# Edge rows copied to PSUM by ScalarE, message turning moved into the branch of unsorted batches, index copies and a fill placed earlier

### Which function is being tuned?

```python
h = relu(layernorm(x))
# layer 0
msg  = relu(h[src] + edge_attr)                    # per edge
aggr = segment_sum(msg, dst)
x = x + relu(((1 + eps) * h + aggr) @ W01 + b01) @ W02 + b02
# layer 1
h = relu(layernorm(x))
bf  = ssp(ssp(exp(-128 * (dist - mu) ** 2) @ W11 + b11) @ W12 + b12)   # ssp = softplus - log 2
msg = h[src] * edge_attr * bf * cut(dist)
x = x + ssp(segment_prod(msg, dst) @ W13 + b13)
```

### What does the change do?

ScalarE copies each batch's edge rows from SBUF to `bank[5]` in PSUM, and VectorE's sum reads them there; the buffer of edge rows is released for it by that copy. TensorE no longer turns the messages of every batch into `bank[5]`: the branch of unsorted batches turns them itself on VectorE. Since `bank[5]` also takes part in the table computation, ScalarE waits for its end (`bad_read`) ahead of `edges_0`. The first four index copies stand ahead of the tables in both layers, with the table of source indices loaded first. GpSimd's fill of `acc` with ones is cut into 25 parts, each made when the product of its group has been computed.

```diff
@@ sync, edges_0
-                    wait(sp, added, b - 3)
+                    wait(sp, e_copied, b - 3)
                     wait(sp, e_turned, b - 3)
                     sp.dma_start(eb[r][:], edge[bass.ds(b, 1)]...).then_inc(e_in[r], 16)
@@ gpsimd
+            pool.dma_start(src_i[:], src_t).then_inc(src_in, 16)
             for tile, dram in consts:
                 pool.dma_start(tile, dram).then_inc(const_in, 16)
...
-            pool.wait_ge(b_hid, NG)
-            nc.gpsimd.memset(acc[:], 1.0).then_inc(acc_ones, 1)
+            for g in range(NG):
+                pool.wait_ge(b_hid, g + 1)
+                nc.gpsimd.memset(acc[:, g * B + 1:(g + 1) * B + 1], 1.0).then_inc(acc_ones, 1)
@@ scalar, edges_0, after the relu of batch s - 2
+                if live(s, 1, NB):
+                    b, r = s - 1, (u - 1) % 4
+                    wait(act, e_in[r], fills(b, r, 4, 16))
+                    wait(act, added, b)
+                    nc.scalar.activation(bank[5][:], eb[r][:], ACT.Copy).then_inc(e_copied, 1)
@@
             act.wait_ge(bias_ready, 1)
+            act.wait_ge(bad_read, 1)
@@ tensor, edges_0
-                    turn(bank[5], lambda t: mb[k][:, t * P:(t + 1) * P])
@@ vector, ahead of the tables
+            dve.wait_ge(src_in, 16)
+            for u in range(4):
+                V.tensor_copy(idx[u][:], src_i[:, u * T:(u + 1) * T]).then_inc(idx0_set, 1)
@@ vector, the branch of unsorted batches
+            blocks, turned = scan_rows[0], start_rows[0]
+            def turn_blocks(tile):
+                Q = 32
+                V.transpose(blocks[:], tile[:])
+                dve.drain()
+                for q in range(4):
+                    for c in range(4):
+                        V.tensor_copy(rows(turned)[c * Q:(c + 1) * Q, :, q * Q:(q + 1) * Q],
+                                      rows(blocks)[q * Q:(q + 1) * Q, :, c * Q:(c + 1) * Q])
+                dve.drain()
...
-                        V.tensor_tensor(column, column, bank[5][:, bass.ds(p + t * P, 1)], ALU.add)
-                    into_acc(first, ready, window, one_edge, acc0)
+                        V.tensor_tensor(column, column, turned[:, bass.ds(p + t * P, 1)], ALU.add)
+                    into_acc(first, ready, window, one_edge, acc0, lambda: turn_blocks(mb[k]))
@@ vector, edges_0
-                    wait(dve, e_in[u], fills(s, u, 4, 16))
-                    V.tensor_tensor(mb[k][:], ga[u][:], eb[u][:], ALU.add).then_inc(added, 1)
+                    wait(dve, e_copied, s + 1)
+                    V.tensor_tensor(mb[k][:], ga[u][:], bank[5][:], ALU.add).then_inc(added, 1)
@@
             dve.wait_ge(codes_ready, 1)
-            for u in range(4):
-                V.tensor_copy(idx[u][:], src_i[:, u * T:(u + 1) * T]).then_inc(idx0_set, 1)
@@ vector, ahead of mlp_0 instead of after the cutoff tables
+            for u in range(4):
+                dve.wait_ge(g0_in[u], landed(NB, u, 4, 64))
+                V.tensor_copy(idx[u][:], src_i[:, u * T:(u + 1) * T]).then_inc(idx1_set, 1)
             pipeline(dve, NG, 2, mlp_0)
...
-            dve.wait_ge(acc_ones, 1)
+            dve.wait_ge(acc_ones, NG)
```

More of the change, by code:

```diff
@@ L163, in program @@
         const_in = sem("const_in")
+        src_in = sem("src_in")
         ends_set = sem("ends_set")
@@ L192, in program @@
         dist_in, g0_in, filt_out = sems("dist_in", 4), sems("g0_in", 4), sems("filt_out", 2)
-        added, hot0, relu0, turned0, win0, acc0 = (sem(n) for n in (
-            "added", "hot0", "relu0", "turned0", "win0", "acc0"))
+        added, hot0, relu0, e_copied, win0, acc0 = (sem(n) for n in (
+            "added", "hot0", "relu0", "e_copied", "win0", "acc0"))
         squared, basis = sem("squared"), sem("basis")
@@ L214, in program @@
             (dst_i[:], dst_t), (prev_i[:], prev_t), (next_i[:], next_t),
-            (base_i[:], base), (src_i[:], src_t),
+            (base_i[:], base),
         ]
@@ L713, in code_of, with into_acc @@
                 return dve.value_load(code[0:1, bass.ds(b, 1)], min_val=0, max_val=AW - P)
-            def into_acc(first, ready, window, one_edge, done):
+            blocks, turned = scan_rows[0], start_rows[0]
[8 more added lines that the diff above has]
+                dve.drain()
+            def into_acc(first, ready, window, one_edge, done, prepare=None):
                 with dve.If(first >= 1):
@@ L723, in into_acc @@
                     dve.sem_inc(edge_loops, 1)
+                    if prepare is not None:
+                        prepare()
                     for t in range(T):
@@ L867, in edges_1 @@
                     V.tensor_tensor_scan(scan[k][:], rest[r][:], bank[k][:], 0.0, ALU.mult, ALU.add).then_inc(scanned, 1)
-            for u in range(4):
-                dve.wait_ge(g0_in[u], landed(NB, u, 4, 64))
-                V.tensor_copy(idx[u][:], src_i[:, u * T:(u + 1) * T]).then_inc(idx1_set, 1)
             dve.wait_ge(b_norm, NG)
             link(V.tensor_copy(node_row, iota[:]))
-            dve.wait_ge(acc_ones, 1)
+            dve.wait_ge(acc_ones, NG)
             for r in range(4):
```

### What did one profiled run look like?

How to read it: one execution, slowest core, us unless ns; L and a number is a source line. 1 busy time by engine, 2 the same in 40 slices (tenths; PEclk the granted TensorE clock), 3 DMA queues, 4 the chain that set the end, 5 groups by cost and what they waited for, 6 DMA issues and landing times.

```text
span 4502.0 us, 87350 instructions
## 1 busy us (share of the span) xinstructions
PE 3265.8 (73%) x19078; PEld 2431.3 (54%) x19078; DVE 3551.3 (79%) x6622; ACT 3026.9 (67%) x6621; POOL 3247.0 (72%) x3376
## 2 busy tenths in 40 slices
PE   3777777777777777777757777777777677677775
PEld 2544444444444444444426666666666666666663
DVE  7888888998988898988876667667667676676676
ACT  5777777777777777777765555555556555555555
POOL 1777777777777777777617777777777777777775
PEclk9999999999999999999988888888888888888888
DMA  5777777777777777777653334344333334343335
GB/s 188 193 204 204 204 205 204 206 206 204 205 206 203 205 205 204 206 205 204 184 184 106 109 106 108 106 108 108 105 109 106 106 108 108 106 108 106 108 107 152
DMA packets 373305, 709.91 MB, mean 158 GB/s; under 512 B 83216, under 2 KB 83344, under 8 KB 372768
## 3 DMA queue, kind: packets, MB, share of 16 engines
q1 hardware_dynamic: 265104, 482.27, 35.5%
q0 software_dynamic: 107664, 223.20, 21.6%
HBM read 569.86 MB, written 135.27 MB: 157 GB/s over the span
## 4 chain that ended last, share of the span: by engine, by line
DMA 39%; issue 26%; POOL 16%; DVE 8%; PE 4%; ACT 3%; DVEq 2%; ACTq 1%; POOLq 0%; SPq 0%
DMA gathered<-h,idx 37%; POOL gathered L350 8%; POOL gathered L332 7%; DVE message L749 2%; PE bank L609 2%; DVE idx L747 2%; PE bank L508 1%; ACT message L486 1%; DVE logs L863 1%; ACT start_rows L484 1%; DVEq L713 1%; DVE idx L837 1%; DVE acc L850 1%; DVEq L747 1%; DMA edges<-x_cols 1%
## 5 line engine op out<-in xcount | busy, mean ns | idle before, releaser
L332 POOL DMA_INDIRECT gathered<-h,idx x1664 | 1624.1, 976 | 598.6 <-issue 397.2
L350 POOL DMA_INDIRECT gathered<-h,idx x1664 | 1570.4, 944 | 537.7 <-issue 443.2
L484 ACT ACTIVATE start_rows<-gathered,cut_start 128x128 f32<-128x128 f32 x1664 | 648.9, 390 | 769.8 <-DMA gathered<-h,idx 742.4
L508 PE MATMUL bank<-ident,message 128*128 128x128 f32 x3428 | 602.5, 305 | 322.7 <-DVE acc L759 261.7
L411 ACT ACTIVATE logs<-logs 128x1024 f32<-128x1024 f32 (+1 forms) x418 | 440.3, 1053 | 387.8 <-DVE logs L740 387.8
L508 PEld LDWEIGHTS bank<-ident,message 128*128 128x128 f32 x3428 | 445.7, 158 | 420.7 <-ACT message L416 355.0
L486 ACT ACTIVATE message<-gathered,cut_rest 128x128 f32<-128x128 f32 x1664 | 642.4, 386 | 0.0
L534 PE MATMUL bank<-basis,w 128*128 128x512 f32 x832 | 470.3, 647 | 234.2 <-ACT basis L440 231.2
L609 PE MATMUL bank<-hot,scan_rows 128*128 128x128 f32 x3328 | 560.6, 322 | 0.0
L603 PE MATMUL bank<-ones_bf 1*128 1x128 bf16 x416 | 95.3, 229 | 581.0 <-DVE acc L850 578.4
L740 DVE SCALAR_TENSOR_TENSOR logs<-logs,bank 128x1024 f32<-128x1024 f32 (+1 forms) x418 | 505.2, 1209 | 3.5 <-ACT logs L428 2.4
(11 more groups left out here) (110 smaller groups left out, 6205.0 us busy)
## 6 DMA issues: line engine op xcount, KB each, us to landing
spread<-in_dist_rows SPq DMA_DIRECT2D x416, 256.0 KB, 3.6
edges<-in_edge SPq DMA_DIRECT2D x416, 256.0 KB, 3.2
filtered_edges<-filtered SPq DMA_DIRECT2D x416, 256.0 KB
edges<-filtered_edges SPq DMA_DIRECT2D x416, 256.0 KB, 2.7
gathered<-h,idx POOLq DMA_INDIRECT x3328
h<-message SPq DMA_DIRECT2D x50, 256.0 KB, 2.1
gathered<-in_x_rows SPq DMA_DIRECT2D x25, 256.0 KB, 2.7
edges<-in_x_cols SPq DMA_DIRECT2D x25, 256.0 KB, 3.6
```

The source lines that it names most:

```text
L332: pool.indirect_dma_start(out=ga[u][:, t * P:(t + 1) * P], out_offset=None, in_=h0_dram, in_offset=bass.IndirectOffsetOnAxis(ap=idx[u][:, ...
L350: pool.indirect_dma_start(out=ga[u][:, t * P:(t + 1) * P], out_offset=None, in_=h1_dram, in_offset=bass.IndirectOffsetOnAxis(ap=idx[u][:, ...
L484: nc.scalar.activation(start_rows[k][:, t * P:(t + 1) * P], ga[u][:, t * P:(t + 1) * P], ACT.Copy, scale=cut_start[:, bass.ds(s * T + t, 1)])
L508: last = nc.tensor.transpose(out_bank[:, t * P:(t + 1) * P], tile_of(t), ident[:])
```

### How fast was the old version?

| | |
|---|---|
| time, median of 3 | 4502.37 us |
| profiled execution: its time, its span | 4503.89 us, 4502.0 us |
| busy, share of span | PE 73%, DVE 79%, ACT 67%, POOL 72% |
| busy in 150 to 2180 us (`edges_0`) | PE 1561.15, DVE 1823.76, ACT 1568.37, POOL 1547.20 of 2030.00 us; granted clock 1.00; DMA share 0.76 |
| busy in 2400 to 4440 us (`edges_1`) | PE 1464.43, DVE 1411.45, ACT 1204.08, POOL 1533.04 of 2040.00 us; granted clock 0.83; DMA share 0.40 |
| end of `mlp_0` | a statistics instruction of VectorE (L652) starts at 2309.37 us and lasts 10.69 us, where others of its kind last 0.29 us; GpSimd's fill of `acc` with ones falls there |

### What happened to the run time?

The edit cost 7.5% of the run time.

The changed kernel takes 4839.33 us (median of 4, 4835.35 to 4846.73) against 4503.59 us of the kernel before on the same chip: ratio 1.0749, 95% interval 1.073 to 1.0767. I had forecast 4491 us, between 4448 and 4540.

The account below looks back on a forecast made before the run. GpSimd's gathers were taken to pace both edge stages, with ScalarE's lengthened loop as long as today's 5.10 us step in the first. Loop +10, second layer's gathers -13, start -4, fill -3 gave -10 us: 4491 us, between 4448 and 4540.

Parts of the forecast that it names:

- TensorE's turning: Both edge stages: TensorE no longer turns messages, work no one waits for; no time was put on it.
- the loop's step of 5.12 to 5.17 us: First edge stage, ScalarE and VectorE: a copy of 0.48 to 0.53 us lengthens their 4.64 us loop to this per batch.
- slow case: First edge stage: ScalarE's copy costs 0.63 us plus another hand-over, loop 5.27 us, +60 us, kernel 4542 us.
- GpSimd's gathers get shorter: First edge stage: moving one message-sum input to PSUM removes 32 ns per gather, 53 us, allowing about 4.98 us a batch.
- ScalarE's wait of 0.93 us: First edge stage before the change: this wait was said to hide the 4.64 us loop of ScalarE and VectorE.
- 0 to +20: First edge stage: the change over 416 batches in us, GpSimd's gain not collected; entered in the sum as +10 us.
- about 4 us are saved at the start: Before the first layer: gathers move up by 16 us, but exponentials waiting for the tables leave about 4 us.
- 13 us at the second layer's gathers: Second layer's start: index copies ahead of the tables let gathers start near 2337 instead of 2350.80 us, saving about 13 us.
- 3 us by the divided fill: Outside the loops: the fill that blocked VectorE for 10.69 us is spread over a busy VectorE stage, saving 3 us.
- the fast one: First edge stage: if ScalarE's loop turned out shorter than GpSimd's, about 4430 us would be possible.

### Why was the prediction wrong?

**The main cause of the outcome.** The change takes 4839.33 us instead of 4503.59 us because VectorE's loop of the first edge stage, 303 instructions long before and 379 after, came to lie so that its own code is fetched again on every turn. The code that lengthened and moved it, the turning of messages in the branch of unsorted batches, is never run. The trace of the changed kernel has 415 packets of the instruction queue in 2000 us of that stage, where the kernel before had none, and VectorE stalls, waiting for nothing that the profile shows, about 3.9 us per turn of four batches ((297.6 + 94.2) us over 101 turns). A turn takes 23.98 us instead of 4 x 5.14 = 20.56 us without stalls; with 102 turns (batches 8 to 415) that is 349 us, and the loss against the same kernel without the stalls is 4835.3 - 4491.0 = 344 us in the profiled executions. Three runs show it from three sides: the whole change with 56 never executed instructions put at the head of VectorE's program takes 4491.52 us; the change without the turning takes 4491.46 us; and the kernel before, with 24 never executed instructions at the head and nothing else, takes 4690.26 us with the same stalls, against 4513.41 us on its chip.

**Why the stalls cost the change twice as much.** The kernel before, shifted by the 24 instructions, has 389 us of stalls and loses 177 us; the changed kernel has 392 us of them and loses 344 us. Between two stalls the former takes 4.62 to 4.64 us a batch, where GpSimd had set a pace of 5.12 us, and so catches up. The changed kernel can't: with ScalarE's copy in it, the loop of ScalarE and VectorE itself takes 5.14 us a batch. This reading comes from the steps in the two traces; no run had the stalls with the copy alone left out.

**The step of the prediction that failed.** The prediction summed only instructions that are executed. It counted TensorE's turning as work saved and put the turning's new code in the branch at nothing, without a reason; that term measured +344 us. It also took the loop's step of 5.12 to 5.17 us for the pace of the stage, and the stage went at 23.98 / 4 = 6.00 us a batch. The range of 4448 to 4540 us and its slow case, a dearer copy on ScalarE, both had no room for it. There was a sign in the trace of before: VectorE waited 286.8 us in the second edge stage for nothing that the profile shows, 90 times, and the instruction queue moved 531 packets, 401 of them between 2700 and 4300 us. The prediction used neither, and in that stage they cost nothing.

**That GpSimd's gathers get shorter when VectorE's message sum reads one input from PSUM** was right. The gathers of the first layer went from 976 to 946 ns on average, beside 944 ns in the second layer before. By the Trainium skill (SBUF — State Buffer, "SBUF: two separate sides") VectorE and GpSimd share one port pair, and a VectorE operation with two SBUF inputs can hold it against a GpSimd operation that reads SBUF. The trace agrees in direction: beside the sum a gather lasted 1.06 us in the kernel before (at 1006.32 us), and between 1000 and 1030 us of the changed one each lasts 0.94 or 0.95 us. No run moved the sum's input alone. The gain was not collected, as foretold: 1624.1 - 1573.5 = 50.6 us of gather time fell away, and GpSimd idled instead.

**That ScalarE's copy makes the loop take 5.12 to 5.17 us** (VectorE's cap, ScalarE's logarithm, relu, copy and exponentials, and the cap again) was right. With the stalls gone the step is 5.14 us, and the copy costs 0.52 us from its start to that of the next instruction (1005.04 to 1005.56 us; it lasts 0.58 us itself). The loop without the copy, put at 4.64 us, shows as 4.62 to 4.64 us in the kernel before with 24 never executed instructions. ScalarE's relu no longer waits for the message sum, and VectorE's cap now does, 0.54 us a batch, for the exponential. One reading was off: ScalarE's wait of 0.93 us was taken to be what hid the loop, but ScalarE still waits 0.77 us for the cap where the loop sets the pace; what hid it was 5.10 - 4.64 = 0.46 us. From the first to the last gather the stage took 2146.1 us instead of 2130.0 us, +16.1 us where 0 to +20 was forecast.

**That about 4 us are saved at the start, 13 us at the second layer's gathers and 3 us by the divided fill** was right for the second and third together, and within 8 us for the start. In the whole change without stalls the first gather starts 17.6 us earlier and `edges_0` ends its gathers 1.5 us earlier (2231.3 against 2232.8 us), where +10 and -4 had been put for loop and start; the gap to the second layer's first gather shrinks from 118.0 to 100.4 us, 17.6 us against 16 forecast for index copies and fill together. The second stage gives 6.2 us back (2082.5 against 2076.3 us), which I had not counted: its first gathers run beside VectorE's tables and last 1.62 to 2.32 us each. The tail gives back 1.9 us. Sum: -1.5 - 17.6 + 6.2 + 1.9 = -11.0 us, and the spans differ by 4491.0 - 4502.0 = -11.0 us. That this lies so near the forecast -10 us is in part luck: the first two parts came out 9 us better than forecast, the last two, put at nothing, 8 us worse.

**The range.** Its two ends lay inside the cases named for them: the slow case gave 4542 us against an end of 4540, the fast one 4430 us against 4448. The slow case was also added up low, since a loop of 5.27 us instead of 5.10 us is +71 us over 416 batches, not +60. Neither bears on the outcome, which no case named.

**Rivals.** That ScalarE writing and VectorE reading PSUM made the stage slow is refuted: both stayed in the two kernels of 4491 us, the one without the turning and the one with 56 never executed instructions. That the length of the loop or the jump over the branch suffices is refuted by the latter, which keeps both. A lower clock of TensorE is seen beside the stalls (0.84 granted between 200 and 2200 us, 1.00 before, 0.98 in the whole change without stalls). But the kernel before with 24 never executed instructions has the stalls at 0.94, the change with 168 of them takes 4808.65 us at 0.89, and at the clock of 0.84 too VectorE's caps stand 5.14 us apart between two stalls (at 1021.90 and 1027.04 us), as without stalls. So I hold the lower clock for a consequence, without a run made for it.

**The instruction store.** By the Trainium skill (Runtime: NRT & Kernel Launch, "Instruction fetch mechanics") an engine holds two blocks of code of 16 KiB, and a taken branch to a block outside them stalls for a fetch. The traces agree that loops are fetched again, and that it depends on where they lie. They differ in size: packets are of 8.2 KB, five a turn, and blocks of 256 instructions fit the loops of the ten kernels under no offset, where blocks of 128 do. What the true blocks and their number are stays open: three counts of mine each failed on a new run (the third had foretold the slow shift by 24 instructions), and the fourth (a loop is fetched again where it touches more than three blocks of 128 instructions) fits all twenty loops but was made last.

**Open.** The changed kernel takes 4839.33 us without a shift, and 4819.37, 4817.67 and 4808.65 us with 106, 126 and 168 never executed instructions, on other chips. With 168 the second stall of the turn falls ahead of VectorE's sum into `acc` instead of its operation on `filtered`; I did not follow the differences further.

### What carries over to other kernels?

Code in a branch that is never taken belongs in the sum when it stands in a loop: compare the loop's instruction count before and after, and look for packets of the instruction queue in the stage and for "issue" stalls once per turn. A loop that is fetched again stalled VectorE by 3 to 4 us a turn here. In the second edge stage that cost nothing; in the first it cost 1.7 us a turn (177 us over 102 turns) while the loop could still catch up, and 3.4 us (344 us) once that loop set the pace. When a change to such a loop measures far worse than its rows say, shift the program by some never executed instructions before judging the change.

### What did the runs show that I had not expected?

- 24 instructions that never run made the kernel before 4.0% slower (4690.26 against 4513.41 us); 100 and 200 of them did nothing (4502.74 and 4500.85 us).
- The fetches of the second edge stage's loop, 401 packets in 1600 us, were free: without them, shifted by 200 never executed instructions, the kernel before took 4500.85 us.
- VectorE's table operations with two SBUF inputs go with much longer gathers than the 1.06 us of one beside the message sum. The timeline of after, GpSimd, at its first gathers:

```profile
85.69 3.89 POOL L333 DMA_INDIRECT gathered<-h,idx  x1 [74.64 <-DVE idx L699]
89.88 1.59 POOL L333 DMA_INDIRECT gathered<-h,idx  x1 [0.30 <-issue]
91.77 1.59 POOL L333 DMA_INDIRECT gathered<-h,idx  x1 [0.30 <-issue]
93.67 0.94 POOL L333 DMA_INDIRECT gathered<-h,idx  x1 [0.30 <-issue]
```

  Table operations of 1.88 us each run there; the fourth gather, after them, is back at 0.94 us.
- Beside GpSimd's one fill of 12,929 columns (10.87 us) a statistics instruction of VectorE lasted 10.69 us; 25 fills of 512 columns take 0.53 us each, and VectorE's statistics in that stage fall from 396 to 294 ns on average.
